# Opening of a ViT layer kernel: order of the first transposes, their fillers, and who evacuates them

**Profile.** The page is one execution under the profiler, slowest core; times in us unless marked ns, Lnnn a source line. Parts: engine busy times, 40 slices in busy tenths (PEclk is TensorE's granted clock), DMA queues, the critical chain, the costliest instruction groups (busy, mean ns, idle before and its releaser), DMA issues.

```text
span 270.0 us, 4983 instructions
## 1 busy us (share of the span) xinstructions
PE 247.7 (92%) x1544; PEld 159.5 (59%) x1544; DVE 180.6 (67%) x539; ACT 143.9 (53%) x263; POOL 82.2 (30%) x98
## 2 busy tenths in 40 slices
PE   6388689999999867999999999999999999999993
PEld 5277679999998867544544455445445444444440
DVE  1587279999997577766866776776776686665222
ACT  1061144557855723567457557656656647646540
POOL 8112536567762540332033033033023123110000
PEclk9779799999999997999999999999999999999999
DMA  7991011100153000000000000000000000000101
GB/s 140 234 180 46 37 39 40 41 13 32 39 184 167 2 0 4 1 0 19 2 19 19 0 19 19 0 19 19 15 5 19 19 0 19 19 1 19 23 0 39
DMA packets 18959, 10.25 MB, mean 38 GB/s; under 512 B 11950, under 2 KB 17710, under 8 KB 18816
## 3 DMA queue, kind: packets, MB, share of 16 engines
q1 hardware_dynamic: 16704, 8.88, 13.4%
q10 hardware_dynamic: 2112, 1.05, 2.0%
q0 software_dynamic: 128, 0.13, 0.2%
HBM read 5.86 MB, written 4.19 MB: 37 GB/s over the span
## 4 chain that ended last, share of the span: by engine, by line
PE 65%; DVE 15%; POOL 6%; ACT 5%; issue 4%; DMA 3%; DVEq 0%; POOLq 0%
PE ps L999 24%; PE ps L991 13%; PE ps L992 11%; PE ps L1011 4%; DMA w_rows<-in_L_attn_Wv_dram 3%; PE ps L976 3%; PE ps L819 2%; POOL xc L328 2%; PE ps L969 2%; DVE s L581 2%; DVE kdiag L617 2%; ACT x_sb L412 2%; DVE qmax L593 2%; DVE s L566 2%; DVE h_sb L559 1%
## 5 line engine op out<-in xcount | busy, mean ns | idle before, releaser
L503 ACT ACTIVATE hid<-ps 128x1024 f32<-128x1024 f32 x64 | 65.5, 1023 | 48.7 <-PE ps L992 47.3
L999 PE MATMUL ps<-hid,w_sb 128*64 128x512 f32 x256 | 69.0, 618 | 0.1
L991 PE MATMUL ps<-xhl,w_hh 128*128 128x512 f32 x128 | 56.4, 440 | 1.3 <-ACT xm L493 1.3
L992 PE MATMUL ps<-xm,w_aug 82*128 82x512 f32 x128 | 50.5, 395 | 0.0
L363 POOL TENSOR_TENSOR rstd<-var,minus_half 128x4 f32<-128x4 f32 x16 | 16.1, 1007 | 108.7 <-DVE var L719 103.5
L991 PEld LDWEIGHTS ps<-xhl,w_hh 128*128 128x128 f32 x128 | 24.3, 190 | 19.0 <-ACT hid L503 13.0
L999 PEld LDWEIGHTS ps<-hid,w_sb 128*64 128x64 f32 x256 | 12.6, 134 | 23.7 <-issue 22.7
L870 PE MATMUL ps<-w_bd,x_pt 128*128 128x128 f32 x192 | 26.7, 285 | 0.0
L870 PEld LDWEIGHTS ps<-w_bd,x_pt 128*128 128x128 f32 x192 | 26.0, 201 | 0.7
L992 PEld LDWEIGHTS ps<-xm,w_aug 82*128 82x128 f32 x128 | 24.4, 191 | 2.8
L493 ACT ACTIVATE xm<-ps 18x128 fp32r<-18x128 f32 x64 | 17.1, 267 | 14.2 <-PE ps L982 13.6
(11 more groups left out here) (112 smaller groups left out, 396.5 us busy)
## 6 DMA issues: line engine op xcount, KB each, us to landing
residual_by_patch<-h_sb SPq DMA_DIRECT2D x8, 256.0 KB, 2.0
h<-residual_by_patch SPq DMA_DIRECT2D x1, 2048.0 KB, 8.0
out_dram<-xc SPq DMA_DIRECT2D x16, 128.0 KB, 2.0
x_sb<-in_x_dram ACTq DMA_DIRECT2D x4, 256.0 KB, 7.7
x_sb<-in_x_dram SPq DMA_DIRECT2D x4, 256.0 KB, 8.9
w_raw<-in_L_ffn_W_dram SPq DMA_DIRECT2D x2, 256.0 KB
posb<-in_L_tok_pos_embed_dram SPq DMA_DIRECT2D x1, 256.0 KB, 10.4
aug_raw<-in_L_ffn_W_dram SPq DMA_DIRECT2D x1, 256.0 KB
```

What stands on the lines that cost most here:

```text
L503: nc.scalar.activation(hid[:, pair % 2], ps[:, at:at + 2, :], ACT.Gelu).then_inc(hid_ready, 1)
L991: nc.tensor.matmul(ps[:, bank, :], w1_hh[:, e, :], xhl[p][:], start=True, stop=False)
L992: mm = nc.tensor.matmul(ps[:, bank, :], w_aug[:, e * HID:(e + 1) * HID], xm[p][:], start=False, stop=True)
L999: mm = nc.tensor.matmul(ps[k * E:(k + 1) * E, B_DOWN, :], w2_sb[:, 2 * pair + k, :], hid[:, pair % 2, k, :], start=False, stop=(pair == 3) ...
```

**Timings so far.**

| what | value |
|---|---|
| median of the runs | 271.67 us |
| span of the profiled execution | 270.0 us |
| TensorE matmul busy in the span | 247.7 us (92%) |
| VectorE busy | 180.6 us (67%) |
| ScalarE busy | 143.9 us (53%) |
| last transfer of a weight lands (w_rows, by the chain of waits) | 11.45 us |
| eight regrouping copies of x | 4.87 to 14.74 us |
| eight evacuations into pt | 15.56 to 20.01 us |
| first embedding matmul starts | 20.07 us |

**Task.**

```python
# x: (8, 1, 128, 512) float32; 8 images, 1024 patches of 8x8 each, embedding 64
patches = xs.reshape(B, 16, 8, 64, 8).transpose(0, 1, 3, 2, 4).reshape(B, 1024, 64)
h = einsum('bnk,ek->bne', patches, W) + b + pos_embed
h = h + attention(layernorm(h))      # 8 heads, softmax of q over features, of k over tokens
h = h + moe(layernorm(h))            # 8 experts of 64x128x64, gelu, top 2 of a gate
```

**Change tried.** The 20 fillers ahead of the weights become 50, the 8 between the weights and the left half go. The weights are transposed after the left half (ahead of bank 4). ScalarE evacuates banks 0, 1, 2, 3, 5 and 7, VectorE banks 4 and 6. In each evacuation the four blocks of a bank become the innermost index, so that four neighbouring elements of `pt` are written in a row and PSUM is read at a stride; before, PSUM was read in a row and `pt` written at a stride of 64 elements. `pt` holds the same values at the same places.

```diff
-            return (pt[:].rearrange("k b g (m a f) -> k f a (b g m)", m=2, a=2)[:, 4 * t:4 * t + 4],
-                    ps[:, t, :].rearrange("k (f a c) -> k f a c", f=4, a=2))
+            return (pt[:].rearrange("k b g (m a f) -> k (b g m) a f", m=2, a=2)[:, :, :, 4 * t:4 * t + 4],
+                    ps[:, t, :].rearrange("k (f a c) -> k c a f", f=4, a=2))
...
-            for t in range(1, 8, 2):
+            for t in (0, 1, 2, 3, 5, 7):
                 act.wait_ge(pt_ps, t + 1)
...
-            for t in range(0, 8, 2):
+            for t in (4, 6):
                 dve.wait_ge(pt_ps, t + 1)
...
-            keep_clock(20, 7)
-            pe.wait_ge(ld_w, 16 * 4)
-            for n in range(4):
-                mm = nc.tensor.transpose(ps[:, 7, n * E:(n + 1) * E],
-                                         w_rows[:, n].rearrange("o a e -> o (a e)"), ident[0:E, 0:E])
-            mm.then_inc(wt_ps, 1)
+            keep_clock(50, 7)
+            def transpose_weights():
+                pe.wait_ge(ld_w, 16 * 4)
+                for n in range(4):
+                    mm = nc.tensor.transpose(ps[:, 7, n * E:(n + 1) * E],
+                                             w_rows[:, n].rearrange("o a e -> o (a e)"), ident[0:E, 0:E])
+                mm.then_inc(wt_ps, 1)
 
             for t in range(8):
-                if t == 0:
-                    keep_clock(8, 0)
+                if t == 4:
+                    transpose_weights()
...
-            pe.wait_ge(pt_act, 4)
-            pe.wait_ge(pt_dve, 4)
+            pe.wait_ge(pt_act, 6)
+            pe.wait_ge(pt_dve, 2)
```

**Outcome.** The edit saved 1.1% of the run time.

The changed kernel takes 267.44 us (median of 20 runs, 266.75 to 270.87); the kernel before, run beside it 20 times, takes 270.80 us. The ratio is 0.9886, with a 95% interval of 0.9864 to 0.9908: faster by 1.1%, or about 3.1 us. The ratio is worked out from the executions that don't lie far above the fastest of their kernel, and is not the quotient of the medians. The profiled execution has a span of 266.7 us, 3.3 us less than the one of before.

A forecast was written before the change was run, and what follows sets the result against it. The prediction took the opening to be bound first by the arrival of x, then by the eight evacuations. An embedding 2.4 to 2.75 us earlier, less a little for a phase change, gave 269.2 us, between 268.2 and 271.4.

The forecast's parts named there:

- two evacuations instead of four on VectorE, banks ready by 16.6 us, embedding 2.4 to 2.75 us earlier: Opening, right half of x: VectorE's evacuations end at 17.0 to 17.6 us, ScalarE's last at 17.25 to 17.65.
- all that follows should move with it: After the embedding starts: a chain of dependences moves earlier with it, by 2.4 to 2.75 us less a little.
- The feared fall of the clock between the halves: Opening, between the halves: TensorE idles nearly 2 us, the clock halves, returning 2 to 3 us: 271.7 us or more.
- the base: Whole kernel before the change: the time the forecast started from, 271.67 us, a median of three runs.
- the gain: Whole kernel: 2.47 us forecast, from the embedding starting 2.4 to 2.75 us earlier, less a little for a phase change.
- a little: Pipeline after the opening: a small deduction from the gain for a phase change, with no size of its own given.

**Why the prediction was right in its mechanism and wrong in its time.**

**The main cause.** The kernel is faster because the first embedding matmul starts sooner behind the arrival of x: in the profiled pair 2.70 us after the last regrouping copy of x instead of 5.33 (this distance is called the lag), and 2.71 instead of 6.03 in a second pair of profiles, in which both kernels had ten more fillers further on. In the first pair 3.24 of the 3.3 us difference in span are there when the embedding starts (0.61 of it x itself, landing sooner by chance), and no later stretch differs by more than 0.11 us. The times agree for TensorE's part of the change, the longer run of fillers and the weights behind the left half: with it put back as before the kernel took 270.36 us, and 2.1 us of the 3.1 were gone by the ratios (0.9965, 0.9933 to 0.9997, against 0.9886).

**The step "two evacuations instead of four on VectorE, banks ready by 16.6 us, embedding 2.4 to 2.75 us earlier" was right.** It was 2.63 us of lag. The prediction named the arrival of x and the evacuations as the limits and mentioned the half clock of the transposes; the lags show that two limits stood side by side. With TensorE's old order and fillers put back, the cheap evacuations and ScalarE's six banks left a lag of 5.48 us, nothing gained, in an execution whose clock rose late, at 17.5 us. With TensorE's part alone, VectorE's four evacuations held the lag at 4.61 us. With TensorE's part and ScalarE's six banks, and only the write order as before, it was 3.22 us; the write order gave the last 0.52, and alone, in the kernel before, nothing that could be measured (270.64 us, ratio 0.9984, 0.9949 to 1.0020; its one profile has a lag of 3.95 us, in an execution whose clock rose early, at 14.5 us). And the new order without the long run of fillers, with 20 instead of 50, left 4.32 us, because the right half's transposes took 3.58 us at mostly half clock instead of 1.97. Each of these lags is of one execution. The times give TensorE's part more weight than the lags do: alone it was worth 2.0 us by the ratio (0.8 to 3.1) where its profile's lag shrank by 0.72, and all the rest of the change without it 0.9 us (0.1 to 1.8). The shortest execution of each kernel goes the same way: 270.33 us before (25 executions), 269.65 without TensorE's part, 268.19 with that part alone, 267.31 with all but the write order, and 266.75 with the whole change. That neither limit gives anything by itself is therefore not shown by the times; and the split of six and two banks was never taken back alone.

**The step "all that follows should move with it" was right** for the profiled pair, where every later stretch is the same within 0.11 us.

**The feared fall of the clock between the halves did not come.** The prediction expected TensorE to idle for nearly 2 us there; it idled for 1.19 in the profiled execution, and the clock stayed at 1.00 from 14.5 to 16.5 us. With ten more fillers further on, the one profile has 2.34 us of idle time at the same place, more than was feared, and the right half still went through in 1.97 us. That way to 271.7 us did not occur in the profiles, but the upper end of the range was spent on it.

**The step that failed is the size of two terms.** The first is the base: 271.67 us was the median of three runs, and 20 runs of the same kernel gave 270.80. Of the 1.76 us by which 267.44 lies under the forecast of 269.2, 0.87 are this. The base moves from one series of runs to the next, too: beside the experiments the same kernel took 271.37 (25 runs) and 271.76 us (11 runs). The second is the gain: 3.36 us between the medians, 3.1 by the ratio (2.5 to 3.7 by its interval), where 2.47 were forecast, with "a little" taken off for a phase change. The lag itself shrank by 2.63 us in the profiled pair, as forecast; the 0.5 to 0.9 us beyond the 2.47 are not fully accounted for. One part of the sum is known to be unsafe: the old opening's lag was read off one execution as if it were fixed. It isn't, since its transposes start at half clock and the clock rose at a different time in each profile. The same TensorE instructions saw it rise at about 14.5, 16.7, 17.4 and 17.5 us in four profiles (two of these kernels had other evacuations, the other two differ only after 23 us), and with the unchanged evacuations the lag was 5.33 us at the 16.7 and 6.03 at the 17.4. The new opening has the clock up before the right half of x comes, and its lag was 2.70 and 2.71 us in two profiles. What the old lag is on average two profiles don't tell: the 6.03 belongs to one of the two longest of six executions (268.2 us, the four others 266.2 to 266.5).

**What stays open.** TensorE also falls to half clock in some of the later thin stretches. In the first projections that costs 1.60 us (18.19 instead of 16.59 from the embedding to the first centring), in the first expert groups 1.56. The profiled pair met it alike, in the projections. How often each kernel meets it over many executions was not settled: ten more fillers ahead of the projections took it away there in both kernels' profiles, but the old kernel then gained 3.5 us, the medians of the two kernels, both with the ten fillers, lay 1.2 us apart (268.29 and 267.08), and the changed kernel's profile showed the half clock in the expert groups instead. So the opening is the whole difference of the profiled pair, but a part of the 3.1 us between many executions may come from where the clock falls later, in either direction.

**What to carry to other kernels.**

Where two engines' queues end within a microsecond of each other ahead of a common wait, count the lag that each would leave alone; here TensorE's cure alone left 4.61 us of 5.33, the evacuations' cure alone 5.48 with a late rise of the clock, and both together 2.70. Fillers belong where they carry the clock up to the arrival of the data, so that the work behind it no longer hangs on the moment at which the clock happens to rise. When differences of a per cent are in question, read a lag counted within the trace beside the times, from more than one profile, and take the base from many runs beside the new kernel's: where the clock can fall in several places, medians move by as much as the change (here by 3.5 us with ten fillers more), and where lag and time disagree, the cause is not settled.

**What the hardware did that was not expected.**

- The clock's rise moves between executions with the same TensorE instructions ahead of it. The run of transposes from about 11.3 us saw it go from 0.50 to 1.00 at 14.5 us in one profile and at 17.5 in another. The Trainium skill, in "TensorE: Matmul & The Clock Gate", section "What's actually happening", says that the unit that watches TensorE's activity does not start anew with the kernel, so that the point of change varies from run to run, by 0.5 us either way. These traces agree that it varies, but the spread is 3.0 us, and the measurement decides.
- At the start the granted clock in the profile doesn't fit the work done. In the changed kernel's windows (time, then busy by engine with instructions, TensorE first, granted clock, DMA share, GB/s) it reads 1.00 from the first filler on, while the fillers take about 0.21 us of TensorE each up to 6 us (3.34 us for 16), and about 0.11 after 6.5 (3.47 us for 32):

```profile
2.00:6.00 4.00, 3.34 (x16) 3.34 (x17) 0.91 (x1) 1.28 (x1) 3.94 (x11) 1.00 1.04 215
6.50:10.00 3.50, 3.47 (x32) 3.23 (x30) 1.72 (x3) 0.00 (x0) 1.73 (x4) 1.00 1.22 235
```

- Reading PSUM at a stride cost ScalarE nothing, and writing `pt` at a stride had cost much. By the timeline's tile view one evacuation took 1.05 us on VectorE and 1.06 on ScalarE (medians) with writes 64 elements apart, and 0.69 and 0.60 with four neighbours in a row; ScalarE's 0.60 is as long as its plain copy of a bank (0.60), while VectorE has no such copy here to compare with. The Trainium skill, in "SBUF — State Buffer", section "Door 1: The DMA port swizzle", says that accesses which stay in the same 16 bytes of SBUF run at full rate and that each step to another 16 bytes is paid for; four float32 in a row are 16 bytes, and these times agree.
